# A gated delta-rule layer with a feed-forward layer on one core: another order of the work behind the last recurrence step

## What was changed

The loop over turns ends with the last step. Behind it each engine has a list of its own for chunks 28 to 31 (`a`, `b`, `c`, `d`). Products of these chunks go to PSUM banks that the recurrence used. The eight transfers that spread the last readout are issued half by SyncE and half by ScalarE. The last chunk's result goes to `yn`, not to `o_st`, and its last norm uses the slot `NORM_IN`. The functions `gate`, `copy_up`, `gelu`, `sq_tanh_of`, `readout` and `gate_product` take their bank from the tables; on ScalarE and VectorE `gate`, `copy_up` and `gate_product` have one more wait in the last two chunks.

```diff
-TURNS = range(-3, NC + 4)
+TURNS = range(-3, NC)
+LAST = range(NC - 4, NC)
+DOWN_BANK = dict(zip(LAST, (X0, X0, X0, A)))
+GATE_BANK = dict(zip(LAST, (F, F, X1, K1)))
+UP_BANK = dict(zip(LAST, (SQ, SQ, SQ, K0)))
+Y_BANK = dict(zip(LAST, (Z, Z, Z, A)))
...
+    def spread_bo(c, rows=range(B)):
         sync.wait_ge(bo_ready, 2 * (c + 1))
         if c:
             sync.wait_ge(y_psum, c)
         else:
             sync.wait_ge(bo_own_zeroed, 1)
-        for b in range(B):
+        for b in rows:
             own = slice(b * NB * IG, (b + 1) * NB * IG)
             sync.dma_start(bo_own[own, :, b], bo[own]).then_inc(bo_spread, 16)
...
+        src = yn if c == NC - 1 else o_st
+        sync.dma_start(out[:, c * CH:(c + 1) * CH, :], src[:, :]).then_inc(out_stored, 16)
...
+    store_out(NC - 4)
+    spread_bo(NC - 1, range(B // 2))
+    for c in range(NC - 3, NC):
+        store_out(c)
...
+        if c >= NC - 3:
+            pool.wait_ge(h1_psum, c)
         nc.gpsimd.tensor_tensor(u[:, ms], gate_t[:, ms], up[:, ms], ALU.mult).then_inc(u_ready[q], 1)
...
-        if k == NC - 1:
-            state_q(T - 1)
+    a, b, c, d = LAST
+    state_q(T - 1)
+    inv_sqrt(NORM_Y, c)
+    inv_sqrt(NORM_O, a)
+    residual(c)
+    up_product(0, b)
+    result(a)
+    inv_sqrt(NORM_X1, c)
+    up_product(1, b)
+    up_product(0, c)
+    up_product(1, c)
+    inv_sqrt(NORM_Y, d)
+    residual(d)
+    inv_sqrt(NORM_X1, d)
+    up_product(0, d)
+    up_product(1, d)
+    inv_sqrt(NORM_O, b)
+    result(b)
+    inv_sqrt(NORM_O, c)
+    inv_sqrt(NORM_IN, NC)
+    result(c)
+    result(d)
...
     def gate(c):
         act.wait_ge(gate_psum, c + 1)
-        nc.scalar.activation(gate_th[:, :, :].rearrange("p m t -> p (m t)"), PS[:, F, :], ACT.Tanh, scale=0.5
+        if c >= NC - 2:
+            act.wait_ge(gate_ready[1], c)
+        nc.scalar.activation(gate_th[:, :, :].rearrange("p m t -> p (m t)"), PS[:, GATE_BANK.get(c, F), :], ACT.Tanh, scale=0.5
                              ).then_inc(gate_tanh, 1)
...
+    def spread_bo_rest(c):
+        act.wait_ge(bo_ready, 2 * (c + 1))
+        act.wait_ge(y_psum, c)
+        for b in range(B // 2, B):
+            own = slice(b * NB * IG, (b + 1) * NB * IG)
+            nc.scalar.dma_start(bo_own[own, :, b], bo[own]).then_inc(bo_spread, 16)
+    def y_norm_last(c):
+        act.wait_ge(x1_ready, c)
+        norm_apply(NORM_Y, yn[:, :], tile_of(Y_BANK[c], 0), yn_ready, c)
+    def x1_norm_last(c):
+        act.wait_ge(x1nT_psum, c)
+        norm_apply(NORM_X1, x1n[:, :], x1[:, c % X1R], x1n_ready, c)
+    def copy_x1nT_last(c):
+        act.wait_ge(gate_psum, c)
+        act.wait_ge(up_psum, c)
+        copy_x1nT(c)
+    def gelu1_last(c):
+        act.wait_ge(h2_psum, c)
+        gelu(g1, h1_psum, g1_ready, c)
+    def gelu2_last(c):
+        act.wait_ge(o_psum, c)
+        gelu(g2, h2_psum, g2_ready, c)
+    def o_norm_last(c):
+        act.wait_ge(o_staged, c)
+        if c < NC - 1:
+            norm_apply(NORM_O, on[:, :], tile_of(DOWN_BANK[c], 0), on_ready, c)
+        else:
+            act.wait_ge(shift_ready[NORM_IN], NC + 1)
+            nc.scalar.activation(on[:, :], tile_of(DOWN_BANK[c], 0), ACT.Identity, bias=shift[:, NORM_IN:NORM_IN + 1],
+                                 scale=crs[:, NORM_IN:NORM_IN + 1]).then_inc(on_ready, 1)
...
-        if k == NC - 1:
-            squash(1, T)
+    a, b, c, d = LAST
+    squash(1, T)
+    copy_up(b)
+    y_norm_last(c)
+    o_norm_last(a)
+    x1_norm_last(c)
+    sq_tanh_of(d)
+    copy_x1nT_last(c)
+    spread_bo_rest(d)
+    gate(c)
+    gelu1_last(b)
+    copy_up(c)
+    y_norm_last(d)
+    x1_norm_last(d)
+    copy_x1nT_last(d)
+    gelu2_last(b)
+    gelu1_last(c)
+    gate(d)
+    copy_up(d)
+    o_norm_last(b)
+    gelu1_last(d)
+    gelu2_last(c)
+    gelu2_last(d)
+    o_norm_last(c)
+    o_norm_last(d)
...
-        if k == NC - 1:
-            add_decayed(T - 1)
-            blend(1, T - 1)
+    def norm_row(n, src, ready, count, c):
+        norm_stats(n, 0, src, ready, count)
+        norm_stats(n, 1, src, ready, count)
+        norm_aggr(n, c)
+    def gate_products(q, c):
+        for m in (2 * q, 2 * q + 1):
+            gate_product(m, 0, c)
+            gate_product(m, 1, c)
+    a, b, c, d = LAST
+    add_decayed(T - 1)
+    blend(1, T - 1)
+    norm_row(NORM_Y, tile_of(Y_BANK[c], 0), y_psum, c + 1, c)
+    gate_products(0, b)
+    norm_row(NORM_O, tile_of(DOWN_BANK[a], 0), o_psum, a + 1, a)
+    norm_shift(NORM_Y, c)
+    gate_products(1, b)
+    norm_shift(NORM_O, a)
+    norm_row(NORM_X1, x1[:, c % X1R], x1_ready, c + 1, c)
+    norm_shift(NORM_X1, c)
+    for part in range(2):
+        for i in range(2):
+            readout(part, i, d)
+    gate_products(0, c)
+    gate_products(1, c)
+    norm_row(NORM_Y, tile_of(Y_BANK[d], 0), y_psum, d + 1, d)
+    norm_shift(NORM_Y, d)
+    norm_row(NORM_X1, x1[:, d % X1R], x1_ready, d + 1, d)
+    norm_shift(NORM_X1, d)
+    gate_products(0, d)
+    gate_products(1, d)
+    norm_row(NORM_O, tile_of(DOWN_BANK[b], 0), o_psum, b + 1, b)
+    norm_shift(NORM_O, b)
+    norm_row(NORM_O, tile_of(DOWN_BANK[c], 0), o_psum, c + 1, c)
+    norm_row(NORM_IN, tile_of(DOWN_BANK[d], 0), o_psum, d + 1, NC)
+    norm_shift(NORM_O, c)
+    norm_shift(NORM_IN, NC)
...
     def sum_q(c, j0, j1):
         if j0 == 0:
             pe.wait_ge(q_used, (c + 1) * CH + SR)
-            if c >= 2:
+            if 2 <= c < NC - 1:
                 pe.wait_ge(up_ready, c - 1)
-            elif c:
+            elif c == 1:
                 pe.wait_ge(bo_ready, 2 * c)
         for j in range(j0, j1):
-            last = nc.tensor.matmul(sq_acc, ident[:, :], Pq[:, c % 2, j].rearrange("p t i -> p (t i)"),
+            last = nc.tensor.matmul(tile_of(K0 if c == NC - 1 else SQ, 0), ident[:, :], Pq[:, c % 2, j].rearrange("p t i -> p (t i)"),
                                     start=(j == 0), stop=(j == N - 1))
...
+    def products_last(w, c, bank, psum):
+        for m in range(MH):
+            last = nc.tensor.matmul(tile_of(bank, m), w[:, m * P:(m + 1) * P], x1nT[:, :], start=(m == 0), stop=True,
+                                    skip_group_check=True)
+        last.then_inc(psum, 1)
+    def transpose_x1n_last(c):
+        pe.wait_ge(x1n_ready, c + 1)
+        if c == NC - 1:
+            pe.wait_ge(x1nT_ready, c)
+        nc.tensor.transpose(psT, x1n[:, :], ident[:, :]).then_inc(x1nT_psum, 1)
+    def gates_last(c):
+        pe.wait_ge(x1nT_ready, c + 1)
+        products_last(w1, c, GATE_BANK[c], gate_psum)
+    def ups_last(c):
+        if c == NC - 1:
+            pe.wait_ge(bo_ready, 2 * NC)
+        else:
+            pe.wait_ge(up_ready, c)
+        products_last(w2, c, UP_BANK[c], up_psum)
+    def hidden_last(w, src, ready, psum, c, n0, n1):
+        if n0 == 0:
+            for r in ready:
+                pe.wait_ge(r, c + 1)
+        for n in range(n0, n1):
+            m, j = divmod(n, MH)
+            last = nc.tensor.matmul(tile_of(GATE_BANK[c], m), w[:, j, m * P:(m + 1) * P], src[:, j],
+                                    start=(j == 0), stop=(j == MH - 1), skip_group_check=True)
+        if n1 == MH * MH:
+            last.then_inc(psum, 1)
+    def hidden1_last(c, n0, n1):
+        hidden_last(h1, u, u_ready, h1_psum, c, n0, n1)
+    def hidden2_last(c, n0, n1):
+        hidden_last(h2, g1, (g1_ready,), h2_psum, c, n0, n1)
+    def project_last(c):
+        pe.wait_ge(bo_spread, (c + 1) * 16 * B)
+        for i in range(NI):
+            last = nc.tensor.matmul(tile_of(Y_BANK[c], 0), bo_own[:, i].rearrange("p b t -> p (b t)"), w_out[:, i],
+                                    start=(i == 0), stop=(i == NI - 1))
+        last.then_inc(y_psum, 1)
+    def down_last(c):
+        pe.wait_ge(g2_ready, c + 1)
+        if c == NC - 4:
+            pe.wait_ge(blended[0], T + 1)
+        elif c == NC - 1:
+            pe.wait_ge(yn_ready, c + 1)
+        else:
+            pe.wait_ge(on_ready, c)
+        for m in range(MH):
+            last = nc.tensor.matmul(tile_of(DOWN_BANK[c], 0), g2[:, m], w3[:, m], start=(m == 0), stop=(m == MH - 1))
+        last.then_inc(o_psum, 1)
...
+    a, b, c, d = LAST
+    half, whole = MH * MH // 2, MH * MH
+    down_last(a)
+    sum_q(d, 0, N)
+    transpose_x1n_last(c)
+    hidden1_last(b, 0, half)
+    gates_last(c)
+    hidden1_last(b, half, whole)
+    ups_last(c)
+    project_last(d)
+    hidden2_last(b, 0, half)
+    hidden1_last(c, 0, half)
+    hidden2_last(b, half, whole)
+    transpose_x1n_last(d)
+    hidden1_last(c, half, whole)
+    gates_last(d)
+    ups_last(d)
+    down_last(b)
+    hidden2_last(c, 0, half)
+    hidden1_last(d, 0, whole)
+    hidden2_last(c, half, whole)
+    hidden2_last(d, 0, whole)
+    down_last(c)
+    down_last(d)
```

More of the change, by code:

```diff
@@ L162, in sandwich @@
         kn_bank = [PS[:, K0 + par, :].rearrange("p (t j) -> p t j", j=N) for par in range(2)]
-        sq_acc = tile_of(SQ, 0)
-        sq_a = tile_of(SQ, 1)
-        sq_b = tile_of(SQ, 2)
```

(37 more changed lines are left out.)

## What the kernel has to compute

```python
x = x + _layernorm(attn(_layernorm(x)))      # x: 8 x 512 x 128
x = x + _layernorm(ffn(_layernorm(x)))

def step(S, inp):                            # attn: 512 steps, S: batch x 4 blocks x 32 x 32
    logits_t, k_t, v_t, beta_t, q_t = inp
    ...                                      # w: weights of the 2 chosen blocks; kn: key, normalized
    retrieved = jnp.einsum('bnij,bnj->bni', S, kn)
    delta = v_t - retrieved
    outer = delta[..., :, None] * kn[..., None, :]
    S_upd = jnp.tanh(beta_t[..., None] * S + outer)
    S_new = (1.0 - w) * S + w * S_upd
    Sq = jnp.einsum('bnij,bj->bni', S_new, q_t)
    block_out = Sq * (Sq * jax.nn.sigmoid(Sq))
    return (S_new, jnp.einsum('bn,bnd->bd', sm, block_out))   # then @ W_out.T

def ffn(x):                                  # 128 -> 512 -> 512 -> 512 -> 128
    h = jax.nn.silu(_tlin(x, w1_w, w1_s)) * _tlin(x, w2_w, w2_s)
    h = jax.nn.gelu(_tlin(h, h1_w, h1_s), approximate=False)
    h = jax.nn.gelu(_tlin(h, h2_w, h2_s), approximate=False)
    return _tlin(h, w3_w, w3_s)
```

## Baseline

| | |
|---|---|
| time, median of 3 runs | 1295.61 us (1294.44 to 1296.4) |
| profiled execution, its own time | 1295.5 us |
| its span | 1293.7 us |
| PE busy | 986.0 us, 76% |
| DVE busy | 1212.3 us, 94% |
| ACT busy | 861.3 us, 67% |
| POOL busy | 1006.0 us, 78% |
| mean granted TensorE clock | 0.974 |

### Profiler output for the unedited kernel

The page is one execution under the profiler, slowest core; times in us unless marked ns, Lnnn a source line. Parts: engine busy times, 40 slices in busy tenths (PEclk is TensorE's granted clock), DMA queues, the critical chain, the costliest instruction groups (busy, mean ns, idle before and its releaser), DMA issues.

```text
span 1293.7 us, 29576 instructions
## 1 busy us (share of the span) xinstructions
PE 986.0 (76%) x7066; PEld 864.9 (67%) x7066; DVE 1212.3 (94%) x6183; ACT 861.3 (67%) x2792; POOL 1006.0 (78%) x2108
## 2 busy tenths in 40 slices
PE   5777778877777777777777777777777777777786
PEld 3666667766666666666666666666666666666786
DVE  4899999999999999999999999999999999999941
ACT  3576666777777777777767777777776777776531
POOL 3788778788888888888888888878888888877732
PEclk9898988999999999999999999999999999998899
DMA  4211111011111101111110111111011111101000
GB/s 147 66 31 30 33 33 21 20 35 33 35 35 35 21 20 35 34 34 36 35 22 18 35 34 34 36 35 23 21 32 34 34 35 33 25 18 28 5 8 7
DMA packets 163135, 41.60 MB, mean 32 GB/s; under 512 B 135312, under 2 KB 152976, under 8 KB 162960
## 3 DMA queue, kind: packets, MB, share of 16 engines
q1 hardware_dynamic: 162688, 39.67, 14.0%
q10 hardware_dynamic: 272, 0.03, 0.0%
HBM read 28.46 MB, written 9.11 MB: 29 GB/s over the span
## 4 chain that ended last, share of the span: by engine, by line
DVE 70%; issue 14%; ACT 7%; PE 5%; SPq 1%; POOL 1%; DMA 1%; ACTq 0%; DVEq 0%; POOLq 0%
DVE S L827 22%; DVE Pk L793 18%; DVE PS L817 9%; ACT PS L585 7%; DVE PS L809 6%; DVE delta L799 5%; DVE cst L852 2%; PE PS L1162 2%; DVE gate_t L867 1%; PE PS L1111 1%; DVE bo L844 1%; DVE shift L860 1%; SPq L318 1%; PE PS L1122 1%; DVE cmv L856 1%
## 5 line engine op out<-in xcount | busy, mean ns | idle before, releaser
L454 POOL TENSOR_TENSOR bS<-S,vb_ring 128x96 f32<-128x96 f32 (+1 forms) x1024 | 417.3, 408 | 215.5 <-DVE S L827 213.6
L580 ACT ACTIVATE G<-S,r_ring 128x96 f32<-128x96 f32 (+1 forms) x1024 | 406.4, 397 | 81.4 <-DVE S L827 34.6
L585 ACT ACTIVATE PS<-PS 128x96 f32<-128x96 f32 (+1 forms) x1024 | 267.8, 262 | 283.1 <-PE PS L1111 142.8
L1111 PE MATMUL PS<-bS,ident 128*128 128x96 f32 x1024 | 239.7, 317 | 246.2 <-DVE PS L809 243.6
L1111 PEld LDWEIGHTS PS<-bS,ident 128*128 128x128 f32 x1024 | 157.1, 193 | 338.2 <-DVE PS L809 336.4
L445 POOL TENSOR_TENSOR Pq<-S,q_ring 128x256 f32<-128x256 f32 x512 | 377.5, 737 | 0.7 <-DVE S L827 0.7
L827 DVE SCALAR_TENSOR_TENSOR S<-PS,r_ring,G 128x96 f32<-128x96 f32 (+1 forms) x1024 | 350.0, 342 | 12.1 <-ACT PS L585 8.8
L1122 PE MATMUL PS<-Pq,ident 128*128 128x128 f32 x2048 | 275.3, 281 | 33.9 <-POOL Pq L445 33.9
L809 DVE TENSOR_TENSOR PS<-delta,PS 128x96 f32<-128x96 f32 (+1 forms) x1024 | 293.5, 287 | 2.9 <-POOL bS L454 0.7
L793 DVE TENSOR_TENSOR Pk<-S,PS 128x96 f32<-128x96 f32 (+1 forms) x1024 | 286.9, 280 | 3.2
L799 DVE TENSOR_REDUCE delta<-Pk 128x3 f32<-128x99 f32 (+1 forms) x1024 | 287.1, 280 | 1.2
(11 more groups left out here) (102 smaller groups left out, 1156.2 us busy)
## 6 DMA issues: line engine op xcount, KB each, us to landing
q_ring<-q_scratch SPq DMA_DIRECT2D x32, 256.0 KB
kn_ring<-kn_scratch SPq DMA_DIRECT2D x32, 256.0 KB, 2.9
vb_scratch<-vb_st SPq DMA_DIRECT2D x32, 128.0 KB, 4.8
vb_ring<-vb_scratch SPq DMA_DIRECT2D x32, 128.0 KB, 2.1
bo_own<-bo SPq DMA_DIRECT2D x256, 8.0 KB, 1.9
x_in<-x_dram SPq DMA_DIRECT2D x32, 64.0 KB
out_dram<-o_st SPq DMA_DIRECT2D x32, 64.0 KB
kn_scratch<-kn_st SPq DMA_DIRECT2D x126, 16.0 KB
```

Source lines behind the costliest of these rows:

```text
L454: nc.gpsimd.tensor_tensor(bS[:, HALF[h]], S[:, (g - 1) % SR, HALF[h]], vb_ring[:, c % 2, 1, HALF[h], s].unsqueeze(2).to_broadcast([P, ROWS ...
L580: nc.scalar.activation(G[:, HALF[h]], S[:, (g - 1) % SR, HALF[h]], ACT.Copy, scale=r_ring[:, c % 2, 1, s:s + 1]).then_inc(G_ready[h], 1)
L585: nc.scalar.activation(U[h], pre[h], ACT.Tanh).then_inc(U_ready[h], 1)
L1111: nc.tensor.matmul(PS[:, A, 0:ROWS[0] * N], ident[:, :], bS[:, HALF[0]].rearrange("p i j -> p (i j)"), start=False, stop=True, skip_group_ ...
```

## Measured

Faster: a run takes 0.67% less time than it did.

The kernel takes 1287.24 us (1284.74 to 1288.36) where it took 1295.72 us in the same comparison. The ratio is 0.9933 with a 95% interval of 0.9918 to 0.9948, so 0.7% faster, about 8.5 us.

The account below looks back on a forecast made before the run. TensorE's work behind the last recurrence step was taken as the floor: matmuls end at 1276.8, plus 1.6 for gelus, 5.4 to the end, 1.8 between span and time, 0.8 for small holes: 1286.4 us, range 1283.8 to 1290.0.

Parts of the forecast that it names:

- TensorE's work is the floor: Behind the last recurrence step: 266 records at 0.113 us from 1246.65 take 30.1 us, ending at 1276.8 if nothing waits.
- The 14 us of idle time that the forecast called holes: Behind the last recurrence step TensorE was busy 41.0 of 55.2 us, with about 14 us of holes around its work.
- The moved down product: Chunk 28's down projection, 8 records, slips ahead of the query sums, which still start near 1239.4.
- The last projection finds its data near 1252.4: Spread on two queues: 2.6 us of issue, arrival near 1252.4; the 48 records ahead of the projection end near 1252.1.
- Norms, residual and transpose of the last chunk: Last chunk: these take some 5.3 us and lie beside 48 further TensorE records, 5.4 us.
- The last chunk's gate chain: Last chunk: its gate chain, about 3 us, lies beside 32 TensorE records.
- Two gelus stay exposed: Last chunk's two gelus wait for chunk 30's second hidden layer and down product: holes of about 0.8 us, together 1.6.
- From the last statistics to the end 5.4 us: End of the span: the way from the last statistics took 5.4 us and stays so.
- The sum of 1283.8 us of span: Whole span: 1276.8 + 1.6 + 5.4 = 1283.8 us; 1.8 us between span and time gives 1285.6.
- the 0.8 us that the forecast added for small holes: Added for engines waiting in fixed order, ScalarE held by issuing DMAs, and some lowered clock: 0.8 us.
- The loop ahead of the stretch keeps its time: Loop up to the last recurrence step: only waits that should be satisfied change, so its time stays.
- A low clock for much of the stretch: TensorE's low clock costs up to 10 us more, ending at 1296; no own chance, same 0.04, slower 0.02 overall.

## Review

### Why the prediction was right

The forecast was 1286.4 us, between 1283.8 and 1290.0; the kernel takes 1287.24 us. The main cause of the 9.0 us by which the stretch from the last query sums to the end became shorter (54.3 to 45.3 us) is that matmuls of one chunk fill TensorE's waits for the gates and norms of another, in banks of their own. With a single bank for gates and hidden layers, and the order that this forces, the stretch took 52.4 us; with only the last projection moved behind the 48 records (matmuls of two other chunks) that had filled the wait behind it, it took 53.2 us. Two queues for the spread and the last result's own buffer stayed in both, and in the second run the banks did too, so the order counts by itself.

- *TensorE's work is the floor: 266 records behind the query sums, at 0.113 us each, end 30.1 us after 1246.65 if nothing waits.* Right. The trace after has them from 1246.69 to 1279.1, 32.4 us with 2.15 us of holes, and its groups run at 1.78 us for 16 records, 0.111 each, at a granted clock of 1.00. The 14 us of idle time that the forecast called holes hold 5.4 us behind the last matmul; the holes between the 266 records were 8.7 us before.
- *The moved down product fits ahead of the query sums.* Right: it ran from 1238.17, and the sums started at 1239.44, 0.04 us later than before. That it is worth 0.9 us is worked out from its 8 records; no run undid it.
- *The last projection finds its data near 1252.4, and the work ahead of it ends near 1252.1.* Right: 1252.39 with 0.24 us of waiting. This rests on the two queues: with all eight transfers on SyncE they issued for 5.20 us, TensorE waited 2.34 us, and the stretch took 47.6 us. The Trainium skill, on the page "DMA: Bandwidth & Descriptors", section "Issuing engines are not separate DMA queues", says that a second issuing engine saves only the time to initiate transfers, which is usually small relative to the transfer itself. The first half agrees with the trace. The second does not carry over to eight transfers of 8 KB in a row: one took 0.65 us to issue and 1.9 us from issue to landing, but the eight issued for 5.20 us on one queue, so issuing was the larger part of the wait.
- *Norms, residual and transpose of the last chunk, 5.3 us, lie beside 5.4 us of fill.* Right to 0.2 us, which TensorE waited. With the fill taken out from between them, the hole was 5.4 us.
- *The last chunk's gate chain, about 3 us, lies beside 32 records.* Right: from the start of its tanh at 1262.90 to the end of its last product at 1265.92 it took 3.0 us, and TensorE went on at 1266.28 without a wait.
- *Two gelus stay exposed for about 0.8 us each.* Right: 0.84 and 0.85 us. The last chunk's first gelu overwrites what the second hidden layer of the chunk before still reads, and its second gelu what that chunk's down product reads.
- *From the last statistics to the end 5.4 us, as before.* Too little by 0.2 us: it took 5.6 us, since the last norm waits for the result of the chunk before. The last result's own buffer was taken for granted and is worth 1.7 us: through the common one GpSimd stood idle for 2.35 us instead of 0.57 ahead of it, until a store was done, and the stretch took 47.0 us. The two results are now 1.0 us apart; before they were 5.5 us apart, and no store was in the way.
- *The sum of 1283.8 us of span.* The profiled execution had 1284.7 us; the 0.8 us that the forecast added for small holes covered this but for 0.1.
- *The loop ahead of the stretch keeps its time.* It did, to 0.04 us, in these two traces. That the median also came within 0.8 us of the forecast is in part luck: over the eight traces of all kernels the query sums started anywhere between 1236.3 and 1240.7.
- *A low clock for much of the stretch is the strongest way to no gain.* It didn't come, and the forecast gave no reason why it shouldn't. The runs suggest one. Before, 32 records took 5.27 us to the next start at a granted clock of 0.68, behind a hole of 3.5 us; with 28 records of matmuls that compute nothing in that hole they took 3.65 us, at 1.00, and the stretch 52.7 us instead of 54.3. So about 1.6 of the 9.0 us came from the clock that is no longer lost once the hole is filled. This is one trace with the hole filled, and chance has a part in the clock: in the loop it fell near 1202 in two of the eight traces and not in the other six. The Trainium skill, on the page "TensorE: Matmul & The Clock Gate", section "HAM oscillation — how this bites in real kernels", tells of matmuls that start at the half clock after each long wait; the traces agree for the longest hole, with 0.50 granted for the 17 records behind 5.4 us of waiting.

The parts don't add up one by one. Undone alone, banks and order cost 7.1 us (1.5 of them by the lowered clock behind a hole), the queues 2.3 and the buffer 1.7, 11.1 in all against 9.0. In the kernel before, the two queues alone made the stretch 0.6 us longer, as the projection stood behind other matmuls there and ScalarE's issuing held up a gelu. The queues pay only once the order has made the last chunk's way the tight one; the buffer was not tried in the kernel before. What the medians of whole runs can show is the large part only: the ratio to the kernel before is 0.9933 (0.9918 to 0.9948) for the change and 0.9997 (0.9985 to 1.001) with one bank and its order; the parts of 0.6 to 2.3 us are read from one trace each.

### What to carry to other kernels

When a software pipeline runs empty, its slots no longer fit: give the last iterations a list of their own in which every wait of one iteration stands beside matmuls of another. The buffers that the finished stage leaves free let you do so. Count the busiest engine's records, find the holes in its timeline, and see what the long ones cost behind them as well: the holes of 3.5 and 5.4 us here cost another 1.7 and 2.2 us by a lowered clock. Side parts such as a second issuing queue or one more buffer are to be measured in the new order, since in the old one they may be worth nothing.

### What the hardware showed

The clock behind a hole on TensorE, as the granted clock and the spacing of records show it, with the length of a hole as its bracket gives it: holes of 2.3 us in four traces were followed by the full rate; of two holes of 2.9 us in one kernel one was followed by a clock of 0.71 and a loss of 1.5 us, the other by 1.00; holes of 3.5 us in two traces were both followed by 0.68 and a loss of 1.7 us; one of 5.4 us by 0.50 and then 0.78, with a loss of 2.2 us. Why the two holes of 2.9 us differed was not found out.

A long hole is not the only thing ahead of a low clock. Between 12 and 17 us ahead of the query sums the clock fell to 0.50 for 4 to 7 us in all eight traces, and no wait of TensorE in the 60 us ahead of that was longer than 1.42 us. From the trace before, the wait and the stretch behind it:

```profile
1222.97 0.74 PE L1111 MATMUL PS<-bS,ident 128*128 128x96 f32 x2 [1.42 <-DVE PS L809]
1223.00:1229.00 6.00, 5.51 (x24) 5.22 (x25) 5.28 (x24) 3.36 (x10) 3.96 (x9) 0.50 0.10 11
```

It fell near 1185 in six of the traces and near 1202 in two, also without a wait over 1.5 us. What sets these off was not tested.
